# A new order and new lags for the pieces of the mixing rounds and the feed-forward chunks

**Profiler page.** How to read it: one execution, slowest core, us unless ns; L and a number is a source line. 1 busy time by engine, 2 the same in 40 slices (tenths; PEclk the granted TensorE clock), 3 DMA queues, 4 the chain that set the end, 5 groups by cost and what they waited for, 6 DMA issues and landing times. The chain is left out here.

```text
span 581.7 us, 10593 instructions; the slowest of 8 cores (568.1 to 581.7 us)
## 1 busy us (share of the span) xinstructions
PE 505.9 (87%) x3500; PEld 275.5 (47%) x3500; DVE 405.7 (70%) x1013; ACT 443.3 (76%) x756; POOL 168.9 (29%) x192
## 2 busy tenths in 40 slices
PE   3844999999999999999999998885889899896766
PEld 1622333333343333433334344443678788774545
DVE  2512566557878578785787668547999999987556
ACT  1442899999989999889998843953688889884554
POOL 9000222002221022210122103005657566655243
PEclk9957999999999999999999998996899999997888
DMA  7899889988988889878793155000000000000000
GB/s 190 215 126 218 218 167 172 159 142 170 179 172 155 123 169 202 181 143 138 105 148 53 19 139 165 2 1 0 1 1 2 1 2 1 2 1 1 1 2 18
DMA packets 22264, 56.76 MB, mean 98 GB/s; under 512 B 6209, under 2 KB 8642, under 8 KB 21954
## 3 DMA queue, kind: packets, MB, share of 16 engines
q1 hardware_dynamic: 22178, 56.03, 50.0%
q10 hardware_dynamic: 32, 0.07, 0.1%
HBM read 34.84 MB, written 17.04 MB: 89 GB/s over the span
## 5 line engine op out<-in xcount | busy, mean ns | idle before, releaser
L576 ACT ACTIVATE att_probs<-att_slot 128x1024 f32<-128x1024 f32 (+2 forms) x296 | 255.8, 986 | 21.0 <-PE att_slot L435 19.6
L473 PE MATMUL att_sums<-att_probs,att_v_strips 128*32 128x512 f32 (+3 forms) x1536 | 153.5, 498 | 0.0
L435 PE MATMUL att_slot<-att_q_rows,att_k_rows 49*128 49x512 f32 (+3 forms) x768 | 120.3, 400 | 18.4 <-DMA att_k_rows<-parts 8.2
L738 DVE SCALAR_TENSOR_TENSOR att_probs<-att_probs,att_causal 128x256 f32<-128x256 f32 x192 | 100.1, 559 | 32.1 <-ACT att_probs L576 31.9
L435 PEld LDWEIGHTS att_slot<-att_q_rows,att_k_rows 49*128 49x128 f32 x768 | 60.3, 190 | 130.9 <-ACT att_probs L576 82.1
L841 POOL TENSOR_TENSOR att_probs<-att_probs 128x1024 f32<-128x1024 f32 (+1 forms) x24 | 44.2, 1842 | 230.3 <-DVE att_probs L732 230.3
L473 PEld LDWEIGHTS att_sums<-att_probs,att_v_strips 128*32 128x32 f32 x1536 | 34.7, 109 | 49.7 <-issue 32.0
L646 DVE SCALAR_TENSOR_TENSOR att_lo<-att_slot,att_hi 128x1024 fp32r<-128x1024 f32 x16 | 19.6, 1224 | 37.5 <-ACT att_hi L561 37.5
L561 ACT ACTIVATE att_hi<-att_slot 128x1024 fp32r<-128x1024 f32 x16 | 16.4, 1024 | 30.8 <-PE att_slot L391 18.8
L732 DVE COPY att_probs<-att_slot 128x1024 f32<-128x1024 f32 (+1 forms) x24 | 22.9, 955 | 23.5 <-PE att_slot L435 23.5
L1460 PE MATMUL mix_ring<-mix_c_xk,mix_from_ck 128*128 128x256 f32 x112 | 27.9, 392 | 8.0 <-DVE mix_c_xk L1781 8.0
(11 more groups left out here) (253 smaller groups left out, 856.8 us busy)
## 6 DMA issues: line engine op xcount, KB each, us to landing
att_q_rows<-parts SPq DMA_DIRECT2D x96, 128.0 KB, 4.6
att_k_rows<-parts SPq DMA_DIRECT2D x96, 128.0 KB, 7.5
parts<-att_hi SPq DMA_DIRECT2D x16, 512.0 KB, 4.2
parts<-att_lo SPq DMA_DIRECT2D x16, 512.0 KB, 6.6
den<-in_xT SPq DMA_DIRECT2D x4, 512.0 KB, 8.6
rec_x_in_tok<-in_x SPq DMA_DIRECT2D x4, 512.0 KB, 6.7
num<-y_strips SPq DMA_DIRECT2D x63, 32.0 KB
den<-y_strips SPq DMA_DIRECT2D x63, 32.0 KB
```

Source lines behind the costliest of these rows:

```text
L435: mm = nc.tensor.matmul(slot[:, to:to + queries.stop - queries.start], k_rows[gi % 2][rows, h, keys], q_rows[gi % 2][rows, h, queries], st ...
L473: mm = nc.tensor.matmul(sums[STRIP * h:STRIP * h + STRIP, from_:to], v_strips[:, j, HPG * gi + h, :], probs[i % RING][:, h, from_ - lo_:to ...
L576: nc.scalar.activation(probs_of(m), scores_of(g, m), ACT.Square).then_inc(squared, 1)
L738: nc.vector.scalar_tensor_tensor(diag, diag, 1.0, causal[:, None, :].to_broadcast([P, n_heads_of(m), P]), ALU.add, ALU.mult).then_inc(prob ...
```

**Old kernel.**

| what | before |
|---|---|
| median of 3 runs | 580.69 us (579.2 to 583.47) |
| profiled execution, its own time | 583.54 us |
| span of the profiled execution, slowest core (4) | 581.7 us |
| spans of the 8 cores | 568.1 to 581.7 us |
| PE busy | 505.9 us (87%) |
| ACT busy | 443.3 us (76%) |
| DVE busy | 405.7 us (70%) |
| POOL busy | 168.9 us (29%) |

**Reference program.**

```python
for l in range(4):
    h = layer_norm(x, ln1_w[l]); prev = time_shift(h)
    k, v = mix(h, prev, mk) @ Wk[l].T, mix(h, prev, mv) @ Wv[l].T
    r = sigmoid(mix(h, prev, mr) @ Wr[l].T)
    x = x + (r * wkv_scan(k, v, decay[l], first[l])) @ Wo[l].T
    h = layer_norm(x, ln2_w[l]); prev = time_shift(h)
    vv = square(relu(mix(h, prev, ck) @ Wck[l].T)) @ Wcv[l].T
    x = x + sigmoid(mix(h, prev, cr) @ Wcr[l].T) * vv
x = layer_norm(x2 + layer_norm(x, lnf_w))
hidden = x @ W1 + b1
imag = w_imag * sin(theta + 0.1 * hidden)
q = hidden + (cos(theta) * w_real + sin(theta) * w_imag) * imag * 0.1
return layer_norm(x + relu(q) @ W2 + b2)
```

**Patch.** On TensorE, ScalarE, VectorE and GpSimd the pieces of a slot stand in another order, and many have another lag. A lag that falls by one while the piece moves from the start of the list to its end, or the reverse, leaves the piece about where it was. No piece is added or removed, and none computes anything else. `PRODUCTS` is changed in the same way as TensorE's list (left out here). On ScalarE and VectorE the functions `angle_of`, `relu_of`, `finish_sum` and the like are as before.

```diff
@@ -1507,30 +1507,30 @@
 def slot(s):
-    ff(s - 7, ff_hide, 3)
-    mixed_at(s - 3, output)
     mixed_at(s - 2, receptance)
-    ff(s - 9, ff_output)
-    ff(s - 6, ff_turn)
+    ff(s - 6, ff_hide, 3)
     at(s - 2, values)
-    ff(s - 7, late_hide, 0)
+    ff(s - 7, late_hide, 1)
+    ff(s - 7, late_hide, 2)
     whole(s - 4, c_values)
-    ff(s - 7, late_hide, 1)
-    ff(s - 6, ff_hide, 0)
+    ff(s - 7, late_hide, 3)
+    ff(s - 5, ff_turn)
+    mixed_at(s - 3, turn_cm)
     at(s - 1, turn_tm)
-    mixed_at(s - 3, turn_cm)
-    ff(s - 6, ff_hide, 1)
-    ff(s - 6, ff_hide, 2)
-    ff(s - 7, late_hide, 2)
+    ff(s - 6, late_hide, 0)
     at(s - 1, keys)
-    ff(s - 7, late_hide, 3)
+    ff(s - 5, ff_hide, 0)
     whole(s - 3, c_receptance)
     whole(s - 3, c_keys, 2)
+    whole(s - 3, c_keys, 0)
     whole(s - 3, c_keys, 3)
-    whole(s - 3, c_keys, 0)
+    ff(s - 12, ff_output)
+    ff(s - 5, ff_hide, 1)
     whole(s - 3, c_keys, 1)
-for s in range(ROUNDS + 9):
+    mixed_at(s - 2, output)
+    ff(s - 5, ff_hide, 2)
+for s in range(ROUNDS + 12):
     slot(s)
@@ -1654,46 +1654,46 @@
 def slot(s):
+    ff(s - 7, angle_of, 1)
+    whole(s - 4, relu_of, 1)
+    whole(s - 4, square, 0)
     whole(s - 4, square, 1)
-    at(s - 2, exp_old)
-    at(s - 2, exp_new)
-    at(s - 2, copy_v)
-    mixed_at(s - 2, exp_lead)
+    ff(s - 7, angle_of, 2)
+    whole(s - 4, square, 3)
     whole(s - 4, exp_cr)
-    ff(s - 8, activation_of, 1)
-    mixed_at(s - 2, exp_r)
-    ff(s - 7, angle_of, 3)
     whole(s - 4, log_cr)
     ff(s - 6, copy_x3_T)
-    ff(s - 8, activation_of, 2)
+    at(s - 2, copy_v)
+    at(s - 2, exp_old)
+    mixed_at(s - 2, exp_r)
+    ff(s - 9, activation_of, 3)
+    if s == FIRST_FF + 6:
+        phase_waves(nc, act, keep["ff"])
+    at(s - 2, exp_new)
+    mixed_at(s - 2, exp_lead)
+    ff(s - 8, sine_of, 2)
+    ff(s - 7, angle_of, 3)
+    whole(s - 4, receptance_of_cr)
+    mixed_at(s - 3, copy_ch)
     at(s - 1, copy_h)
-    mixed_at(s - 3, copy_ch)
     whole(s - 3, share_of_ch)
-    whole(s - 4, receptance_of_cr)
     mixed_at(s - 2, log_r)
+    ff(s - 8, activation_of, 0)
     mixed_at(s - 2, log_bottom)
-    if s == FIRST_FF + 7:
-        phase_waves(nc, act, keep["ff"])
-    ff(s - 7, sine_of, 0)
+    ff(s - 8, sine_of, 3)
+    ff(s - 8, activation_of, 1)
     at(s - 1, copy_k)
     mixed_at(s - 2, inverse)
-    ff(s - 8, activation_of, 3)
+    whole(s - 3, relu_of, 2)
+    whole(s - 3, relu_of, 0)
+    ff(s - 7, sine_of, 0)
+    ff(s - 6, angle_of, 0)
+    ff(s - 8, activation_of, 2)
+    whole(s - 3, square, 2)
     ff(s - 7, sine_of, 1)
-    ff(s - 7, sine_of, 2)
-    ff(s - 6, angle_of, 0)
-    ff(s - 6, angle_of, 1)
-    ff(s - 7, sine_of, 3)
-    ff(s - 6, angle_of, 2)
-    whole(s - 3, relu_of, 2)
-    whole(s - 3, square, 2)
     whole(s - 3, relu_of, 3)
-    whole(s - 3, relu_of, 0)
-    whole(s - 3, square, 3)
-    ff(s - 7, activation_of, 0)
-    whole(s - 3, relu_of, 1)
-    whole(s - 3, square, 0)
-for s in range(ROUNDS + 8):
+for s in range(ROUNDS + 9):
     slot(s)
@@ -1957,68 +1957,74 @@
 def slot(s):
-    ff(s - 5, fx_statistics)
-    ff(s - 6, normalise_x3)
-    ff(s - 10, fo_aggregate)
-    mixed_at(s - 3, add_time_mix)
-    ff(s - 5, fx_aggregate)
-    ff(s - 7, round_off, 1)
-    ff(s - 8, add_wave, 2)
+    ff(s - 5, fs_statistics)
+    if s == 2:
+        tm_aggregate(1)
+    ff(s - 5, fs_aggregate)
     if s != 2:
         at(s - 1, tm_aggregate)
-    ff(s - 8, add_wave, 3)
-    mixed_at(s - 3, cm_statistics)
+    whole(s - 4, cap_cr)
     if s != 2:
         at(s - 1, tm_add_eps)
-    ff(s - 5, fx_add_eps)
+    mixed_at(s - 3, add_time_mix)
+    mixed_at(s - 3, cm_statistics)
+    ff(s - 10, fo_statistics)
+    if s == 1:
+        finish_rows(nc, dve, keep, 1)
+    ff(s - 5, fs_add_eps)
+    if s == 2:
+        tm_add_eps(1)
     mixed_at(s - 3, cm_aggregate)
+    mixed_at(s - 3, cm_add_eps)
+    ff(s - 8, add_wave, 2)
     mixed_at(s - 2, cap_lead)
-    mixed_at(s - 3, cm_add_eps)
-    ff(s - 7, round_off, 2)
-    ff(s - 5, centre)
     mixed_at(s - 2, cap_r)
+    if s == 0:
+        finish_sum(nc, dve, keep, 1)
+    at(s - 1, tm_normalise)
+    mixed_at(s - 3, cm_normalise)
+    ff(s - 17, normalise_last)
+    ff(s - 10, fo_aggregate)
+    ff(s - 5, normalise_x3)
+    at(s - 2, denominator)
+    ff(s - 7, round_off, 3)
+    whole(s - 4, gated_values)
+    ff(s - 8, add_wave, 3)
+    if 2 <= s < NCH:
+        finish_rows(nc, dve, keep, s)
+    mixed_at(s - 2, add_denominator)
+    whole(s - 4, add_channel_mix)
+    whole(s - 3, cmix_k)
     ff(s - 10, fo_add_eps)
-    ff(s - 7, round_off, 3)
-    at(s - 1, tm_normalise)
-    ff(s - 11, normalise_last)
-    ff(s - 9, add_residual)
-    mixed_at(s - 3, cm_normalise)
-    at(s - 2, denominator)
-    ff(s - 5, sum_x3)
-    ff(s - 9, fo_statistics)
     at(s - 2, numerator)
-    ff(s - 5, fs_statistics)
-    mixed_at(s - 2, add_denominator)
-    whole(s - 4, gated_values)
-    whole(s - 3, cmix_k)
     mixed_at(s - 2, add_logs)
-    if s == FIRST_FF + 7:
-        phase_coefficient()
-    ff(s - 7, add_wave, 0)
-    ff(s - 5, fs_aggregate)
-    whole(s - 4, add_channel_mix)
     if s == 1:
-        finish_sum(nc, dve, keep, 1)
         finish_sum(nc, dve, keep, 2)
-        negate_decay()
-        finish_rows(nc, dve, keep, 1)
-        tm_statistics(1)
-        tm_aggregate(1)
-        tm_add_eps(1)
-    at(s - 1, running_maximum)
+    ff(s - 6, round_off, 0)
+    ff(s - 4, fx_statistics)
     if s == 1:
         finish_sum(nc, dve, keep, 3)
-    ff(s - 5, fs_add_eps)
-    mixed_at(s - 2, divide)
-    ff(s - 7, add_wave, 1)
-    whole(s - 3, cap_cr)
-    ff(s - 6, round_off, 0)
-    if 2 <= s < NCH:
-        finish_rows(nc, dve, keep, s)
     if s != 1:
         at(s, tm_statistics)
-for s in range(ROUNDS + 11):
+    at(s - 1, running_maximum)
+    mixed_at(s - 2, divide)
+    ff(s - 7, add_wave, 0)
+    ff(s - 6, round_off, 1)
+    if s == 0:
+        negate_decay()
+    if s == 1:
+        tm_statistics(1)
+    ff(s - 7, add_wave, 1)
+    ff(s - 6, round_off, 2)
+    ff(s - 9, add_residual)
+    if s == FIRST_FF + 6:
+        phase_coefficient()
+    ff(s - 4, fx_aggregate)
+    ff(s - 4, fx_add_eps)
+    ff(s - 4, centre)
+    ff(s - 4, sum_x3)
+for s in range(ROUNDS + 17):
     slot(s)
@@ -2095,31 +2101,33 @@
 def slot(s):
-    if s != 2:
-        at(s - 1, tm_rsqrt)
+    ff(s - 33, fo_rsqrt)
+    if s == 3:
+        finish_power(nc, pool, keep, 3)
+    ff(s - 8, fraction_of, 3)
+    at(s - 2, weigh_new)
+    mixed_at(s - 2, weigh_lead)
+    if s == 0:
+        finish_power(nc, pool, keep, 1)
+    ff(s - 13, add_b2)
+    mixed_at(s - 2, add_numerator)
+    ff(s - 7, fraction_of, 0)
+    ff(s - 4, fx_rsqrt)
+    ff(s - 4, fs_rsqrt)
+    ff(s - 7, fraction_of, 1)
     if s == 1:
-        finish_power(nc, pool, keep, 1)
         finish_power(nc, pool, keep, 2)
+    mixed_at(s - 1, lead_argument)
+    at(s - 1, old_argument)
+    if s == 1:
         tm_rsqrt(1)
-    mixed_at(s - 3, cm_rsqrt)
-    ff(s - 5, fx_rsqrt)
+    at(s - 1, new_argument)
     ff(s - 7, fraction_of, 2)
-    at(s - 2, weigh_new)
-    ff(s - 7, fraction_of, 3)
-    mixed_at(s - 2, weigh_lead)
-    ff(s - 7, add_b2)
-    ff(s - 28, fo_rsqrt)
-    mixed_at(s - 2, add_numerator)
-    ff(s - 5, fs_rsqrt)
-    ff(s - 6, fraction_of, 0)
-    ff(s - 6, fraction_of, 1)
-    at(s - 1, old_argument)
-    at(s - 1, new_argument)
-    mixed_at(s - 1, lead_argument)
-    if s == 1:
-        finish_power(nc, pool, keep, 3)
-for s in range(ROUNDS + 28):
+    if s != 1:
+        at(s, tm_rsqrt)
+    mixed_at(s - 2, cm_rsqrt)
+for s in range(ROUNDS + 33):
     slot(s)
```

More of the change, by code:

```diff
@@ L1358, in mixing_and_feed_forward @@
         PRODUCTS = (
[L1359 to L1364, removed]
+            ("receptance", 0, 2), ("ff_hide", 3, 6), ("values", 0, 2), ("ff_late_hide", 1, 7),
+            ("ff_late_hide", 2, 7), ("c_values", 0, 4), ("ff_late_hide", 3, 7), ("ff_turn", 0, 5),
+            ("turn_cm", 0, 3), ("turn_tm", 0, 1), ("ff_late_hide", 0, 6), ("keys", 0, 1),
+            ("ff_hide", 0, 5), ("c_receptance", 0, 3), ("c_keys", 2, 3), ("c_keys", 0, 3),
+            ("c_keys", 3, 3), ("ff_output", 0, 12), ("ff_hide", 1, 5), ("c_keys", 1, 3),
+            ("output", 0, 2), ("ff_hide", 2, 5),
         )
```

**Estimate beforehand.** It took every engine to be nearly full in the mixing stage's steady part. About 3 us from the full slots and 2 us from the tail gave 580.7 - 5 = 576 us, range 568 to 586 us.

**After the run.** Change in run time: +0.73%.

The changed kernel took 584.66 us, median of 12 runs, against 580.36 us before, median of 12: 1.0073 times as long, 95% interval 1.0054 to 1.0092, so slower by 0.7%.

A forecast was written before the change was run, and what follows sets the result against it.

The forecast's parts named there:

- the gain of 0.25 us in each of 12 full slots: Mixing stage's full slots: TensorE waits of 0.88 us go, one of 0.6 us comes; about 3 us saved in all.
- The normalisation ran free: VectorE's second normalisation, freed of GpSimd's later-starting weighing, was to fall from 1.43 to about 0.60 us.
- The wait of the keys for the copy of h: Full slots: time mix's turn now directly ahead of the keys, so TensorE waits for ScalarE's copy, estimated 0.6 us.
- The tail: From the stream's last sum to the first late product, 6.9 us before: feed-forward chunks' norms start earlier, about 2 us less.
- The way to the slower side: ScalarE's pieces ahead of the copy of h hold the keys 0.45 us longer in each of 12 slots: about 586 us.

**Why the prediction was wrong.**

The main cause of the outcome is ScalarE's new order in the last rounds. There TensorE has little between one round and the next, ScalarE waits up to 5.3 us for the values, and the change put the two exponentials of the running sum behind that wait instead of into it. With this one copy put back behind the exponentials in three slots the stage took 188.2 us instead of 193.2, and the kernel was level with the one before (1.0007 times, 0.9956 to 1.0058); with the same copy moved ahead in the kernel before, the stage grew from 187.9 to 192.4 us and the kernel took 1.0114 times as long (1.0044 to 1.0184).

Round 15 on core 4 shows the path. VectorE's running denominator waits for the exponentials, VectorE makes the channel keys' input behind it, and TensorE's next output product stands behind the channel keys.

| us from the start of round 14's output product to | before | after | copy put back | before, copy ahead |
|---|---|---|---|---|
| the denominator | 4.14 | 5.66 | 3.56 | 5.79 |
| the channel keys | 8.36 | 8.23 | 6.03 | 9.42 |
| round 15's output product | 10.20 | 11.80 | 9.20 | 12.70 |
| (length of the channel keys) | 1.99 | 3.78 | 3.34 | 3.45 |

The change starts the denominator 1.5 us later, yet the keys no later. In the kernel before, the numerator, with 1.47 us of waiting, stood ahead of the keys' input in VectorE's list; in the new list it stands behind. With the copy put back the keys start 2.3 us earlier than before; the early copy gave that away. That the output product then comes 1.6 us later than before goes, on this core, with the keys at half speed.

So TensorE's clock has a part in the loss, which no run measured by itself. It ran at two levels, 1.2 and 2.4 GHz. From round 13's to round 15's first sum the mean granted clock of a core was 0.73 to 0.81 of the full one before, 0.65 to 0.82 after, 0.80 to 0.84 with the copy put back, and 0.61 to 0.77 with the copy moved ahead in the kernel before. The one core of the changed kernel that kept 0.82 took 18.7 us for this stretch, against a median of 18.1 before; the seven others took 19.4 to 22.3 us. So most of the 3.6 us lost there came where the clock was lower as well. How they divide between the later sums and the clock stays open.

The forecast was 576 us, 4.7 us faster; 584.66 us were measured, 4.3 us slower. Point by point:

- **The steps that failed are the gain of 0.25 us in each of 12 full slots, and the last rounds, which the sum put at nothing.** The forecast took the early copy of the values as a gain and never asked what the same order does in rounds 13 to 15, where the neighbouring pieces are missing. The full slots came out at 9.24 us against 9.19: nothing gained where 3 us were counted. Rounds 13 to 15 cost 3.6 us, and 1.8 us more were lost between rounds 11 and 13. Of these, about 0.8 us came back when the time mix's turn and copy were put ahead of the channel mix's again; the copy moved ahead in the kernel before cost 0.7 us there; the rest stays open.
- **The normalisation ran free, as forecast (1.43 to 0.59 us), but the 0.25 us a slot did not follow.** The step assumed that nothing else would meet GpSimd's work. In the full slots before, the normalisation's two pieces ran 0.82 us over the time mix's (2 x (752 - 344) ns). After, the denominator ran 0.58 us over its time before (1,322 against 740 ns), its sum with the lead term 0.17 us and the running maximum 0.07 us: about 0.82 us again. Holding GpSimd's weighing back freed the denominator and slowed two other sums by 0.54 and 0.28 us; the slot went to 9.54 us. The Trainium skill, "SBUF — State Buffer", section "Who interferes with whom", says that a VectorE instruction with two SBUF inputs contends with a GpSimd instruction that reads SBUF. The denominator's rows agree: 0.74 us before, 1.32 us beside the weighing.
- **The wait of the keys for the copy of h was estimated at 0.6 us, and measured 0.61 us.** A wait of 0.22 us of the output product for VectorE was not foreseen; with it TensorE's waits in a full slot came to 0.83 us, against 0.88 before.
- **The tail was forecast about 2 us shorter, and became 1.5 us shorter** behind the last sum (21.7 to 20.2 us). The chain there no longer runs through the first chunk's norm, which now comes a slot earlier. That term held.
- **The way to the slower side was named, at 586 us, but in the wrong place**: it had the keys wait longer in each full slot, and left out the tail's 2 us. The full slots lost 0.05 us each, so that the measured time lies near 586 is luck; the queue behind ScalarE's list did its harm where ScalarE idled before.

The 0.8 us lost up to round 1 were not tried.

**What to carry to other kernels.**

An order of work that is tuned on the full part of a software pipeline has to be priced again in its last rounds: there an engine that was full idles, and a piece that needs a late input should stand behind the pieces that could fill its wait. Where two engines disturb each other, moving one piece can move the loss to whatever then runs beside it, as it did here twice, so add up the slowed pieces before and after instead of crossing one out. And compare two traces from a mark at the start of the changed stage: the spans here differed by 1.1 us where the stage differed by 5.4.

**What was not expected of the hardware.**

A scan on VectorE (128x256, both inputs in SBUF) took 0.74 us in the kernel before and 1.32 us beside a GpSimd multiplication of 0.73 us. With that multiplication held back, a plain addition of two SBUF tensors went from 411 to 947 ns on average. On core 4 of the changed kernel TensorE fell to half its clock at 525, 532 and 542 us, each time less than 1 us behind a wait of 2.92, 1.50 and 1.61 us; the four channel-key products of round 15 (eight records) then took 3.78 us instead of 1.99.
